# First batch of an attention and expert kernel: key columns in two pieces on ScalarE's queue, and its softmax ahead of batch 1's normalisation

## The diff under test

Batch 0's key columns are issued by ScalarE's queue in two pieces of 804 and 797 keys, and both split steps and the score matmuls work and wait piece by piece. In SyncE's queue batch 1's x now stands ahead of batch 0's mask, and batch 0's context rows ahead of the mask rows; batch 1's columns wait for the second low piece. On VectorE batch 0's maximum and exp bias come ahead of batch 1's normalisation, and the bias rows of all batches come last. On ScalarE the first exp comes ahead of the store of these rows and of the split of batch 1's columns. The integer mask rows lie in another part of the attention buffer. TensorE turns the identity 10 times and not 14 at the start, and 16 times more after the first scores.

```diff
--- before.py
+++ after.py
@@ -96,6 +96,8 @@
 
     assert E == PAIRS and FIRST_UNITS % 4 == 0 and FIRST_UNITS <= ROOM
 
+    PIECES = (slice(0, SCORE_CHUNKS // 2 * CW), slice(SCORE_CHUNKS // 2 * CW, SK))
+
     def batch_part(t):
         return P if t < KT - 1 else TAIL
 
@@ -165,7 +167,7 @@
         probs = attention[:, SKE:SKE + 2 * SK].rearrange("p (a n) -> p a n", a=2)
         probs_t = attention[:, SKE + 2 * SK:SKE + 2 * SK + KT * P]
 
-        mask_i = attention[0:B, SKE:SKE + SK].bitcast(I32)
+        mask_i = attention[0:B, SKE + 2 * SK:SKE + 3 * SK].bitcast(I32)
         mbias_rows = attention[0:B, SKE + SK:SKE + 2 * SK]
         smax = sb("smax", [P, RING])
         smax2 = sb("smax2", [P, RING])
@@ -258,7 +260,10 @@
         s_mbias = [sem(f"mbias_loaded{j}") for j in range(2)]
         s_x = [sem(f"x_loaded{j}") for j in range(2)]
         s_ctx = [sem(f"ctx_loaded{j}") for j in range(2)]
+        s_ctxt_first = [sem(f"first_ctxt_piece_loaded{h}") for h in range(2)]
         s_ctxt = sem("ctxt_loaded")
+        s_piece_high = sem("first_ctxt_piece_high")
+        s_piece_low = sem("first_ctxt_piece_low")
         s_ctxt_high = sem("ctxt_high")
         s_ctxt_low = sem("ctxt_low")
         s_mask = sem("mask_loaded")
@@ -402,7 +407,7 @@
 
             def load_columns(b):
 
-                wait(sp, s_ctxt_low, b)
+                sp.wait_ge(*((s_piece_low, 2) if b == 1 else (s_ctxt_low, b - 1)))
                 sp.dma_start(ctxt_in[:], ctx_cols[b]).then_inc(s_ctxt, 16)
 
             def load_mask_bias(b):
@@ -430,11 +435,10 @@
             load_x(0)
             for dst, src in ((wqt_sb[:], wq_t), (wkt_sb[:], wk_t), (bq_col[:], bq), (bk_col[:], bk)):
                 sp.dma_start(dst, src).then_inc(s_consts_qk, 16)
-            load_columns(0)
+            load_x(1)
             sp.dma_start(mbias[:, 0, 0:SK].bitcast(I32), mask[0].partition_broadcast(P)).then_inc(s_mbias[0], 16)
+            load_rows(0)
             sp.dma_start(mask_i, mask).then_inc(s_mask, 16)
-            load_x(1)
-            load_rows(0)
             for dst, src in ((wv_sb[:], wv), (wr_in[:], w_router_t), (bv_rows[:], bv.partition_broadcast(P)),
                              (norm_col[:], norm_scale)):
                 sp.dma_start(dst, src).then_inc(s_consts, 16)
@@ -672,6 +676,8 @@
         @block.scalar
         def _(act):
 
+            for h in range(2):
+                act.dma_start(ctxt_in[:, PIECES[h]], ctx_cols[0][:, PIECES[h]]).then_inc(s_ctxt_first[h], 16)
             act.wait_ge(s_pool, 3)
             act.activation(warm[:], minus_half[:, 0:1], ACT.Exp)
 
@@ -791,10 +797,15 @@
             def split_ctxt(i, j):
 
                 b = 2 * i + j
-                act.wait_ge(s_ctxt, 16 * (b + 1))
+                act.wait_ge(s_ctxt, 16 * b)
 
                 wait(act, s_scores, QT * (b - 1))
                 act.activation(ctxt_high[:, j, 0:SK], ctxt_in[:], ACT.Copy).then_inc(s_ctxt_high, 1)
+
+            def split_first_ctxt(h):
+
+                act.wait_ge(s_ctxt_first[h], 16)
+                act.activation(ctxt_high[:, 0, PIECES[h]], ctxt_in[:, PIECES[h]], ACT.Copy).then_inc(s_piece_high, 1)
 
             def split_up_weights(e):
 
@@ -804,12 +815,13 @@
                 act.activation(wup_high[:, bass.ds(e, 1)], wup_in[:].unsqueeze(1), ACT.Copy,
                                scale=norm_col[:]).then_inc(s_wup_high, 1)
 
+            split_first_ctxt(0)
             prep_xt(0, 0)
-            split_ctxt(0, 0)
+            split_first_ctxt(1)
+            exp_unit(0, 0)
             act.wait_ge(s_mrows, 1)
             act.dma_start(mbias_dram, mbias_rows).then_inc(s_mstore, 16)
             split_ctxt(0, 1)
-            exp_unit(0, 0)
 
 
             def block_xt(m):
@@ -1060,11 +1072,17 @@
             def split_ctxt(i, j):
 
                 b = 2 * i + j
-                dve.wait_ge(s_ctxt_high, b + 1)
+                dve.wait_ge(s_ctxt_high, b)
 
                 wait(dve, s_scores, QT * (b - 1))
                 dve.tensor_tensor(ctxt_low[:, j, 0:SK], ctxt_in[:], ctxt_high[:, j, 0:SK].bitcast(F32),
                                   ALU.subtract).then_inc(s_ctxt_low, 1)
+
+            def split_first_ctxt(h):
+
+                dve.wait_ge(s_piece_high, h + 1)
+                dve.tensor_tensor(ctxt_low[:, 0, PIECES[h]], ctxt_in[:, PIECES[h]], ctxt_high[:, 0, PIECES[h]].bitcast(F32),
+                                  ALU.subtract).then_inc(s_piece_low, 1)
 
             def split_up_weights(e):
 
@@ -1195,21 +1213,25 @@
             dve.tensor_copy(wqbk_rows[:], ps_turn[:, 0, D:2 * D + 1])
             dve.tensor_copy(side_sb[:], ps_turn[:, 0, 2 * D + 1:2 * D + 2]).then_inc(s_wqkc, 1)
             dve.wait_ge(s_pad, 3)
+            split_first_ctxt(0)
             gt_first(0, 0)
             gt_second(0, 0)
-            split_ctxt(0, 0)
+            split_first_ctxt(1)
+            dve.wait_ge(s_ones1, 1)
+            query_bias(0, 0)
+            ln1_stats(0, 1)
+            ln1_moments(0, 1)
+            ln1_var(0, 1)
             dve.wait_ge(s_mbias[0], 16)
             dve.tensor_scalar(mbias[:, 0, 0:SK], mbias[:, 0, 0:SK].bitcast(I32), 0, MASKED, ALU.is_equal,
                               ALU.mult).then_inc(s_mfirst, 1)
-            dve.wait_ge(s_mask, 16)
-            dve.tensor_scalar(mbias_rows, mask_i, 0, MASKED, ALU.is_equal, ALU.mult).then_inc(s_mrows, 1)
-            dve.wait_ge(s_ones1, 1)
-            query_bias(0, 0)
-            ln1(0, 1)
             dve.wait_ge(s_mfirst, 1)
             maximum(0, 0)
             bias_sum(0, 0)
             bias(0, 0)
+            ln1_norm(0, 1)
+            dve.wait_ge(s_mask, 16)
+            dve.tensor_scalar(mbias_rows, mask_i, 0, MASKED, ALU.is_equal, ALU.mult).then_inc(s_mrows, 1)
 
             dve.wait_ge(s_iota, 1)
             dve.wait_ge(s_consts, N_CONSTS)
@@ -1397,7 +1419,7 @@
                     pe.transpose(ps_turn[:, 1, 0:P], ident[:], ident[:])
 
             pe.wait_ge(s_ident, 1)
-            warm_up(14)
+            warm_up(10)
             pe.wait_ge(s_consts_qk, N_CONSTS)
             pe.wait_ge(s_pad, 3)
 
@@ -1424,10 +1446,12 @@
                 j = k // 2
                 if 0 in chunks:
                     pe.wait_ge(s_gtc, 2 * i + j + 1)
-                    pe.wait_ge(s_ctxt_low, 2 * i + j + 1)
+                    wait(pe, s_ctxt_low, 2 * i + j)
 
                     wait(pe, s_max, u)
                 for c in chunks:
+                    if u == 0 and c in (0, SCORE_CHUNKS // 2):
+                        pe.wait_ge(s_piece_low, 1 + c // (SCORE_CHUNKS // 2))
                     products = ((gt_high, ctxt_high), (gt_high, ctxt_low), (gt_low, ctxt_high))
                     for m, (queries, keys) in enumerate(products):
                         last = pe.matmul(ps_scores[:, c], queries[:, j, (k % 2) * P:(k % 2 + 1) * P],
@@ -1571,6 +1595,7 @@
             prep_gt(0, 0)
             warm_up(12)
             score(0, 0, range(SCORE_CHUNKS))
+            warm_up(16)
 
             def rank_batch(b):
```

## What the kernel has to compute

```python
def _L0_xattn_ref(hm_tokens, text_tokens, text_mask, Wq, bq, Wk, bk, Wv, bv):
    Q = hm_tokens @ Wq + bq
    K = text_tokens @ Wk + bk
    V = text_tokens @ Wv + bv
    scores = jnp.einsum('bqd,bkd->bqk', Q, K) / jnp.sqrt(jnp.float32(d))
    scores = jnp.where(text_mask[:, None, :] == 0, jnp.float32(NEG), scores)
    attn = jax.nn.softmax(scores, axis=-1)
    return jnp.einsum('bqk,bkd->bqd', attn, V)
...
x = x + _L0_xattn_ref(_layernorm(x, axis=-1), ctx_1024, mask_BxS2_ik0, ...)
x = x + _L0_ffn_ref(_layernorm(x, axis=-1), ...)   # RMS norm, router, top 2 of 8 experts, gated up, down
```

## Where the time went without the edit

| what | value |
|---|---|
| time, median of 3 runs | 399.37 us (398.77 to 400.51) |
| span of the profiled execution | 398.0 us |
| TensorE busy | 368.8 us, 93% |
| VectorE busy | 319.5 us, 80% |
| ScalarE busy | 272.1 us, 68% |
| GpSimd busy | 221.0 us, 56% |
| share of TensorE in the chain that ended last | 86% |

### One profiled run, no edit

How to read it: one execution, slowest core, us unless ns; L and a number is a source line. 1 busy time by engine, 2 the same in 40 slices (tenths; PEclk the granted TensorE clock), 3 DMA queues, 4 the chain that set the end, 5 groups by cost and what they waited for, 6 DMA issues and landing times.

```text
span 398.0 us, 10027 instructions
## 1 busy us (share of the span) xinstructions
PE 368.8 (93%) x2634; PEld 341.5 (86%) x2634; DVE 319.5 (80%) x1354; ACT 272.1 (68%) x646; POOL 221.0 (56%) x377
## 2 busy tenths in 40 slices
PE   6599999999999999999999999779999999999940
PEld 6499999999999999999999999768877788888830
DVE  3858889889899898898898899766777777777684
ACT  3247867867867877877877766656676677787730
POOL 6103213565575575476476565437777776666660
PEclk9689999999999999999999999998999999999985
DMA  6894484484584674664763751311333443333767
GB/s 212 248 323 121 147 292 132 156 285 136 198 269 134 216 246 143 231 228 142 249 215 141 262 163 42 89 30 53 82 84 100 115 109 98 92 82 94 265 252 225
DMA packets 57846, 66.65 MB, mean 167 GB/s; under 512 B 5920, under 2 KB 49200, under 8 KB 57792
## 3 DMA queue, kind: packets, MB, share of 16 engines
q1 hardware_dynamic: 51520, 55.15, 44.6%
q0 software_dynamic: 4320, 8.92, 6.6%
q10 hardware_dynamic: 1952, 1.94, 1.4%
HBM read 53.88 MB, written 12.11 MB: 166 GB/s over the span
## 4 chain that ended last, share of the span: by engine, by line
PE 86%; DVE 5%; issue 3%; DMA 2%; POOL 1%; ACT 1%; DVEq 0%; ACTq 0%; POOLq 0%; SPq 0%
PE ps L1468 24%; PE ps L1433 18%; PE ps L1623 13%; PE ps L1450 11%; PE ps L1651 7%; PE ps L1640 3%; PE ps L1596 2%; PE ps L1419 2%; PE ps L1495 2%; DVE base_all L1336 1%; DMA attention<-parts 1%; DVE attention L1330 1%; PE ps L1488 1%; PE ps L1478 1%; PE ps L1413 1%
## 5 line engine op out<-in xcount | busy, mean ns | idle before, releaser
L1468 PE MATMUL ps<-attention,ctx_sb 128*128 128x128 f32 (+1 forms) x832 | 107.6, 278 | 0.0
L1468 PEld LDWEIGHTS ps<-attention,ctx_sb 128*128 128x128 f32 (+1 forms) x832 | 99.0, 192 | 0.0
L654 POOL DMA_INDIRECT parts<-mbias,blk_x x71 | 70.0, 986 | 30.4 <-ACT mbias L847 20.4
L581 POOL DMA_INDIRECT rows_in<-kept,place x64 | 72.5, 1134 | 17.6 <-issue 17.6
L726 ACT ACTIVATE attention<-ps 128x512 f32<-128x512 f32 x96 | 55.5, 597 | 19.8 <-PE ps L1450 19.8
L1450 PE MATMUL ps<-ident,attention 128*128 128x128 f32 (+1 forms) x416 | 64.0, 276 | 0.4 <-ACT attention L726 0.4
L548 POOL TENSOR_TENSOR rstd<-ve,minus_half 128x2 f32<-128x2 f32 x32 | 22.9, 715 | 74.8 <-DVE ve L1009 74.8
L948 DVE CUSTOM_DVE_ANT_0 attention<-ps,mbias 128x1608 f32<-128x1608 f32 x32 | 58.5, 1828 | 7.3 <-issue 6.4
L711 ACT ACTIVATE attention<-attention,ebias 128x1601 f32<-128x1601 f32 x32 | 52.3, 1635 | 8.7 <-DVE ebias L966 8.6
L1433 PE MATMUL ps<-ctxt_high,gt_high 128*128 128x402 f32 x128 | 50.5, 394 | 5.4 <-DVE smax L948 3.4
L1450 PEld LDWEIGHTS ps<-ident,attention 128*128 128x128 f32 (+1 forms) x416 | 51.1, 142 | 3.8 <-ACT attention L726 0.7
(11 more groups left out here) (164 smaller groups left out, 779.4 us busy)
## 6 DMA issues: line engine op xcount, KB each, us to landing
ctxt_in<-ctx_cols SPq DMA_DIRECT2D x16, 800.5 KB
ctx_sb<-ctx_rows SPq DMA_DIRECT2D x16, 768.0 KB
mbias<-mbias_dram SPq DMA_DIRECT2D x15, 800.5 KB, 5.4
blk_x<-rows_in SPq DMA_DIRECT2D x71, 65.0 KB, 1.9
attention<-parts SPq DMA_DIRECT2D x6, 512.0 KB, 5.8
x_in<-x SPq DMA_DIRECT2D x16, 128.0 KB, 2.1
wup_in<-w_up_t SPq DMA_DIRECT2D x8, 256.0 KB, 4.9
out<-base_all ACTq DMA_DIRECT2D x6, 256.0 KB, 2.4
```

The costliest lines, as they stand in the source:

```text
L581: pool.indirect_dma_start(rows_in, bass.IndirectOffsetOnAxis(ap=place[:, c, u:u + 1], axis=0), kept[:, u % KEPT, c], None).then_inc(s_scat ...
L654: pool.indirect_dma_start(parts, bass.IndirectOffsetOnAxis(ap=blk_x[:, m % XR, D:D + 1].bitcast(I32), axis=0), blk_y[:, m % YR], None).the ...
L1468: last = pe.matmul(ps_o[:, 0:P], ctx_sb[0:n, j, t], probs_t[0:n, t * P:(t + 1) * P], start=t == 0, stop=t == KT - 1)
```

## Timing with the edit

About level: a run takes 0.5% more time than it did.

| | time, median | ratio to before (95% interval) |
|---|---|---|
| before | 399.37 us (398.26 to 400.51) | |
| changed | 401.25 us (400.42 to 403.29) | 1.005 (1.0028 to 1.0072) |

The change makes the kernel slower by half a per cent, 1.9 us by the medians. Each median is that of seven executions. The profiled execution has a span of 399.7 us against 398.0.

A forecast was written before the change was run, and what follows sets the result against it. TensorE, busy in every stretch from 20 us on, was taken to set the end. A gain of 3.4 us at the exp, less 1.7, less a few tenths, gave 1.5 us: 397.8 us, range 396.3 to 399.6.

The forecast's parts named there:

- The mechanism of the loss: SyncE's queue: the late store holds back batch 1's mask bias and batch 2's columns; ScalarE waits about 0.9 us.
- the columns' early issue: Start of the kernel: key columns issued at about 0.8 us and not 3.12, both pieces landed by 5.5.
- the scores end near 12: TensorE, batch 0: second low piece ends near 10.2, scores near 12, so the maximum runs near 12.8 to 14.6.
- The term of 3.4 us gained at the exp: ScalarE, first exp: starts near 15.1 and not 18.54, 3.4 us gained there.
- the load behind the store: SyncE's queue: batch 1's mask bias load, held back by the late store, moves from 17.39 to about 19.1.
- the wait behind the store: ScalarE: batch 2's columns end near 31.3, wanted at 30.4, so it waits about 0.9 us.
- TensorE's slack of 0.9: TensorE takes the exp's result at 36.09, 0.9 us after it ends at 35.2, absorbing part of ScalarE's wait.
- The forecast's own worst case: Early columns delay x and weights, mask rows and store slip past 18 us, batch 2's columns stall TensorE: 400.3 us.
- the chance of 0.10 for slower: Whole kernel: chance 0.10 that the change makes it slower.
- the 0.55 given to that: Whole kernel: chance 0.55 that the time stays within half a per cent.
- the added turns may hold the clock up: TensorE, 15 to 20 us: the 16 added turns may raise the clock from 0.50; the wait for ScalarE stays.
- the early softmax: Batch 0: maximum near 12.8 to 14.6 and exp near 15.1, an earlier start of TensorE's unbroken work.

## Afterwards

### Why the prediction was wrong

**The main cause.** The changed kernel is slower because the mask bias rows of all 16 batches are made and stored behind the first maximum and exp, which holds back the loads queued behind them. The rows' operation moved from 12.05 to 19.36 us and the load that needs the store from 17.39 to 22.67. Batch 2's key columns stand behind that load in SyncE's queue; they were issued at 25.97 and not at 20.66, ScalarE waited 2.03 us for them, and TensorE, which sets the end, idled 1.74 us. With the store alone put back ahead of the first maximum the kernel took 399.55 us against 401.25 for the changed one and 399.37 before it. With the store left late and only the queue's order changed, so that batch 2's columns go out ahead of the load that needs it, it took 399.13.

**How firm the sizes are.** In both of these runs some executions had a mean granted clock of 0.985 or more and were 1.2 us shorter than the others; the changed kernel had none of that kind. Among the executions at 0.983 or less the two took 399.97 us (8 executions) and 400.1 (4) against 401.25, so 1.3 and 1.1 us of what was won back are free of that difference. With the late store alone put into the kernel before, it took 400.30 us, and TensorE had no wait of this kind. The columns landed there at 33.47 and not at 34.87, and ScalarE, behind a stretch of TensorE at a clock of 0.50, was ready only at 33.28 and not at 32.84. So a late store is not a stall by itself; that depends on when ScalarE comes to ask for the columns.

**The direction failed.** The forecast was 397.8 us, a gain of 1.5, with a range up to 399.6; the time was 401.25. The mechanism of the loss stood in the forecast, and its effect was even counted, but as a part that only lessened the gain.

**The first failed step: the columns' early issue was taken as free for the other loads.** The forecast's sum had nothing for it; it had both pieces landed by 5.5 us and the first maximum at 12.8. The first piece landed 3.7 us after its issue and the second 4.6, near 5.8, but they shared the DMA engines with x and the weights. A weight load took 4.2 us from issue to landing against 1.9 before. VectorE could begin with x at 4.23 and not 2.94, and the first weight product ran at 6.75 and not 5.05. By the Trainium skill, page "DMA: Bandwidth & Descriptors", section "Issuing engines are not separate DMA queues", transfers started by different engines run on the same 16 DMA engines and interleave; the trace agrees: the weights on one queue took 4.2 us while the pieces of the other were in flight. With the columns moved back behind the weights on SyncE's queue the weights landed in 2.0 us, the first product ran at 5.04 and the kernel took 400.05 us. The interval of that run overlaps the changed kernel's, so in the time at the end this step alone is not clear of noise.

**The second failed step: TensorE's rate at the start.** The forecast had the scores end near 12. Before, TensorE turned the identity until the first product at 5.05, and the 12 further turns took 1.47 us. In the changed kernel 10 turns ended at 4.40, TensorE idled 2.35 us, and the 12 turns took 2.77. As it works in order, the first scores began at 13.12, although VectorE had their queries ready at 11.94. The first ones followed each other at 0.33 us, those after 15.2 us at 0.18. For 402 columns that is 1.2 GHz and nearly 2.4, the engine's two levels, though the profile's granted clock shows 1.00 for the stretch. Even with the weights in time the 12 turns took 2.77 us behind 10 and an idle 0.64, so the early split gained nothing at the scores: they began at 11.40, as before (11.38). When the faster pace comes is not the same in every execution. With the same start it came at 15.2 us here, at 14.7 with the store put back early, and before 13.1 with only the queue's order changed. Whether 14 turns would have kept the rate was not tried.

**What came of both.** The first maximum ran at 16.64, 3.8 us behind the forecast and 0.7 behind the kernel before. The term of 3.4 us gained at the exp was a loss of 0.4 (18.96 against 18.54). Everything that was placed behind it slipped too: the bias rows were forecast to end near 16.8 and ended at 20.34, the load behind the store was forecast at 19.1 and ran at 22.67. Between these two the forecast had left 2.3 us, where the kernel before had taken 4.4, and gave no reason; it came out at 2.3, with the DMA engines idle by then. That was luck.

**The third failed step: the wait behind the store was undersized.** The forecast had ScalarE wait about 0.9 us for batch 2's columns, with TensorE's slack of 0.9 absorbing part. It waited 2.03, although it was itself 0.75 late. The mechanism was right and the size off, mostly for the reason above: the store's time hung on a softmax that came 3.8 us later than forecast. The slack was misread as well. The forecast took the turn at 36.09 for the first thing that TensorE wants of ScalarE behind the exp. In the kernel before, TensorE multiplies an attention output (o_t) already at 35.70, and ScalarE copies that output only behind the exp, until 35.41. That leaves 0.29 us, and the changed kernel absorbed just that (2.03 less 1.74).

**The forecast's own worst case** was 400.3 us by just this route. It had the right parts with too small sizes and lay outside the stated range. As a time it is within half a per cent of the kernel before, so it did not stand within the chance of 0.10 for slower. The measured 401.25 is just within half a per cent as well, and the 0.55 given to that does not tell such a loss from no change.

**What was right.** Once the loads allow it, a kernel with the early softmax is faster. With the columns on SyncE's queue, the bias rows made and stored ahead of the first maximum, and their integer rows loaded early, the first maximum ran at 14.66 and the kernel took 397.44 us, ratio 0.994 (0.9917 to 0.9962). Even there the maximum was 1.9 us later than the forecast's 12.8. That the added turns may hold the clock up fits the rows: with the 16 turns behind the first scores the granted clock was 1.00 from 15 to 25 us, where it had been 0.50 and 0.69. The query product and the turn behind it then took 0.70 and 0.60 us and not 1.06 each, and the second unit's maximum was only 0.63 us late (24.99 against 24.36) although the copy that starts its stage was 1.50 late (22.20 against 20.70). No run leaves the turns out, so how the gain splits between the order on VectorE and the turns was not separated.

**The order of loads decided it a second time.** With the store early and the columns behind the weights, but the integer rows still loaded behind the context rows, VectorE waited 2.23 us for them ahead of the first maximum. TensorE idled 2.50 us, its clock was 0.50 from 20 to 25 us, and the kernel took 400.29. Only the place of that one load separates it from the 397.44.

### What to carry to other kernels

Before moving a small operation behind a long one, follow what it releases across the queues. Here a store of 100 KB held back 2.9 MB of loads, since everything behind the waiting load waited with it: SyncE's queue issued nothing from 12.87 to 22.67 us. If it cannot be early, let loads that do not need it go first; that alone took the kernel from 401.25 to 399.13 us. A load started earlier on another engine's queue was paid for here by the loads that share the DMA engines, so put the small ones that the critical chain needs first ahead of it, on the same queue. And measure slack up to the first consumer of anything the late engine makes: here 0.9 us of slack was 0.29.

### What the runs showed of the hardware

Two bulk pieces (402 and 398.5 KB) on ScalarE's queue stretched the small weight loads on SyncE's queue from 1.9 to 4.2 us and the 0.5 KB bias column from 2.3 to 4.1. The same store of 100 KB took 4.3 us to land while the DMA engines were full, 2.3 us when they were idle, and 4.4 us when it was issued at 19.42 us with other loads beside it. So the store placed late landed faster, but by less than its delay. An idle TensorE time of 2.50 us was followed by a granted clock of 0.50 from 20 to 25 us, with 16 turns of the identity right ahead of it; with the same turns and an idle time of 0.41 us the clock stayed at 1.00. At the start of the kernel the granted clock reads 1.00 while 128x402 products follow each other at 0.33 us and not 0.18, and three executions with the same start went over to the faster pace at 15.2, 14.7 and before 13.1 us.
